# Two-layer graph network: another order on three engines, and rows spread by TensorE at the start

## The edit

On VectorE `p2_low` comes after the moments of the second layer norm, `shift(1)` comes ahead of `attention`, and the adjacency is turned one round earlier, after `finish`. On ScalarE `norm` comes ahead of `aT_high`, and the late first norms ahead of `y1_high`. On GpSimd `adjT_low` runs one round later, right behind `power(1)`, and no longer at the end of the round. The rows `aw`, `bv`, `bk`, `b3` are loaded once; TensorE multiplies them by a tile of ones, which spreads them (and sums the three rows of `bk`), and ScalarE copies the results to SBUF. Loads are issued in another order, the second and third convolution weights are cut a step later, and there are fewer filler transposes.

```diff
-BUSY_BEFORE, BUSY_BETWEEN, BUSY_SECOND, BUSY_TAIL = 19, 18, 19, 16
+BUSY_FIRST, BUSY_BEFORE, BUSY_BETWEEN, BUSY_TAIL = 11, 7, 8, 16
...
 # loads (sync engine)
-            sp.dma_start(aw_bc[:], aw.rearrange("(h d) o -> o h d", h=2).to_broadcast([P, 2, D]))\
-              .then_inc(score_weights_in, 16)
-            sp.dma_start(bv_bc[:], row(bv).to_broadcast([P, D])).then_inc(score_consts_in, 16)
+            sp.dma_start(aw_row[:], aw.rearrange("(o d) x -> o (d x)", o=1)).then_inc(score_rows_in, 16)
+            sp.dma_start(bv_row[:], row(bv)).then_inc(score_rows_in, 16)
...
+            sp.dma_start(bk_rows[:], bk).then_inc(bias_rows_in, 16)
+            sp.dma_start(b3_row[:], row(b3)).then_inc(bias_rows_in, 16)
...
 # GpSimd, one round
                 if b is not None:
                     power(1, b, k - LAG_B)
+                if b is not None and not second(i):
+                    adjT_low(b, (k - LAG_B) % ROUND)
                 if (n := LATE_NORMS.get(i)) is not None:
                     power(0, n, n)
-                if first(i):
-                    sum_biases()
...
-                if (n := here(i, 0)) is not None:
-                    adjT_low(n, k)
-                if first(i):
-                    gcn_weights_low()
+                if first(i):
+                    gcn_weights_low((0,))
+                if second(i):
+                    gcn_weights_low((1, 2))
+                    adjT_low(0, 0)
...
 # ScalarE, before the rounds
             first_norm(0, 0)
+            rows_copied()
...
+            def rows_copied():
+                act.wait_ge(score_rows_spread, 2)
+                act.activation(aw_bc[:].rearrange("p h d -> p (h d)"), bank_2[:], ACT.Copy).then_inc(score_rows_copied, 1)
+                act.activation(bv_bc[:], bank_T[:, 0:D], ACT.Copy).then_inc(score_rows_copied, 1)
+
+            def biases_copied():
+                act.wait_ge(bias_rows_spread, 2)
+                act.activation(bias_h[:], bank_3[:, 0:D], ACT.Copy).then_inc(bias_rows_copied, 1)
+                act.activation(bias_out[:], bank_3[:, D:2 * D], ACT.Copy).then_inc(bias_rows_copied, 1)
...
 # ScalarE, one round
-                if a is not None:
-                    aT_high(a, k)
                 if b is not None:
                     norm(b, kb)
+                if a is not None:
+                    aT_high(a, k)
                 if c is not None:
                     layer_result(1, c)
...
-                if a is not None:
-                    y1_high(a, k)
-                    adjT_high(a, k)
                 if (n := LATE_NORMS.get(i)) is not None:
                     first_norm(n, n % ROUND)
+                if second(i):
+                    gcn_weights_high((1,))
+                if a is not None:
+                    y1_high(a, k)
+                if second(i):
+                    gcn_weights_high((2,))
+                    adjT_high(0, 0)
+                if a is not None and not first(i):
+                    adjT_high(a, k)
...
 # VectorE, one round
-                    moments(1, b, kb, lambda: p2_low(a, k) if a is not None else None)
+                    moments(1, b, kb, lambda: None)
                     guard_variance(1, b, kb)
-                elif a is not None:
+                if a is not None:
                     p2_low(a, k)
-                if a is not None:
+                if second(i):
                     turn_adj(a, k)
-                if a is not None:
-                    attention(a, k)
                 if b is not None:
                     shift(1, b, kb)
+                if a is not None:
+                    attention(a, k)
...
                 if d is not None:
                     finish(d, kd)
+                if nxt is not None:
+                    turn_adj(nxt, kn)
...
 # TensorE
             pe.wait_ge(ident_made, 1)
+            keep_busy(BUSY_FIRST)
+            pe.wait_ge(row_ones_made, 1)
+            pe.wait_ge(score_rows_in, 16 * 2)
+            matmul(bank_2[:], ones[0:1, :], aw_row[:], True, True).then_inc(score_rows_spread, 1)
+            matmul(bank_T[:, 0:D], ones[0:1, :], bv_row[:], True, True).then_inc(score_rows_spread, 1)
             keep_busy(BUSY_BEFORE)
...
-                if second(i):
-                    keep_busy(BUSY_SECOND)
...
+                if first(i):
+                    pe.wait_ge(bias_rows_in, 16 * 2)
+                    matmul(bank_3[:, 0:D], ones[:], bk_rows[:], True, True).then_inc(bias_rows_spread, 1)
+                    matmul(bank_3[:, D:2 * D], ones[0:1, :], b3_row[:], True, True).then_inc(bias_rows_spread, 1)
```

More of the change, by code:

```diff
@@ L78, in gnn_kernel @@
         ab_bc = sb("ab_bc", [P, 1])
-        bk_bc = sb("bk_bc", [P, K, D])
+        aw_row = sb("aw_row", [1, 2 * D])
+        bv_row = sb("bv_row", [1, D])
+        bk_rows = sb("bk_rows", [K, D])
+        b3_row = sb("b3_row", [1, D])
+        ones = sb("ones", [K, P])
         scratch = sb("scratch", [P, 6, D])
@@ L83, in gnn_kernel @@
         c_sum = sb("c_sum", [P, 2])
-        bias_h = sb("bias_h", [P, G, D])
-        bias_part = sb("bias_part", [P, D])
-        bias_out = sb("bias_out", [P, G, D])
+        bias_h = sb("bias_h", [P, D])
+        bias_out = sb("bias_out", [P, D])
         bias_col = [sb(f"bias_col{n}", [P, C]) for n in range(2)]
@@ L165, in gnn_kernel @@
         score_consts_in = sem("score_consts_in")
-        biases_in = sem("biases_in")
+        score_rows_in, bias_rows_in = sem("score_rows_in"), sem("bias_rows_in")
+        row_ones_made = sem("row_ones_made")
+        score_rows_spread, bias_rows_spread = sem("score_rows_spread"), sem("bias_rows_spread")
+        score_rows_copied, bias_rows_copied = sem("score_rows_copied"), sem("bias_rows_copied")
+        columns_in = sem("columns_in")
         p2_weights_in = sem("p2_weights_in")
@@ L173, in gnn_kernel @@
         wva_made, bva_made, c_summed = sem("wva_made"), sem("bva_made"), sem("c_summed")
-        bias_h_made = sem("bias_h_made")
         k_weights_hi = sem("k_weights_hi")
@@ L265, in rows_seen, with each_graph @@
             return 16 * (P // SQUARE) * ((i - ON_TENSOR) // 2 + 1)
-        BIAS_LOADS = 1 + G + 2
+        def each_graph(row):
+            return row.rearrange("p (o d) -> p o d", o=1).to_broadcast([P, G, D])
         block = ctx.enter_context(nc.Block())
@@ L325, in _ @@
             load_adj_blocks(0, 0)
+            sp.dma_start(bk_rows[:], bk).then_inc(bias_rows_in, 16)
+            sp.dma_start(b3_row[:], row(b3)).then_inc(bias_rows_in, 16)
+            load_adj_blocks(1, 1)
             sp.dma_start(w_raw[:, K], W1.rearrange("(c p) d -> p c d", p=P)).then_inc(gcn_weights_in[0], 16)
[L327 to L331, removed]
             for n, b in enumerate((b1, b2)):
                 sp.dma_start(bias_col[n][:], b.rearrange("(c p) -> p c", p=P),
-                             allow_slow_non_contiguous=True).then_inc(biases_in, 16)
+                             allow_slow_non_contiguous=True).then_inc(columns_in, 16)
+            load_x(2)
             for n, w in ((1, W2), (2, W3)):
@@ L339, in one @@
             def one(i, k):
-                if first(i):
-                    load_x(2)
                 if (n := here(i, -3)) is not None:
@@ L360, in _ @@
         def _(pool):
+            pool.memset(ones[:], 1.0).then_inc(row_ones_made, 1)
             pool.memset(ident[:], 0.0).then_inc(ident_zero, 1)
@@ L391, in out_bias @@
                 if first(i):
-                    pool.wait_ge(biases_in, 16 * BIAS_LOADS)
+                    pool.wait_ge(bias_rows_copied, 2)
                 if after(i, 4):
                     pool.wait_ge(out_made, i - 3)
-                pool.tensor_tensor(x1b[k][:], x1[k % 2][:], bias_out[:], ALU.add).then_inc(x1b_made, 1)
+                pool.tensor_tensor(x1b[k][:], x1[k % 2][:], each_graph(bias_out[:]), ALU.add).then_inc(x1b_made, 1)
             def hT_low(i, k):
@@ L415, in k_weights_low, with gcn_weights_low @@
                 pool.tensor_tensor(lo, w_raw[:, n], plain(hi), ALU.subtract).then_inc(signal, 1)
-            def gcn_weights_low():
-                for n in range(K):
+            def gcn_weights_low(layers):
+                for n in layers:
                     pool.wait_ge(gcn_weights_hi, n + 1)
@@ L427, in _ @@
                 k_weights_low(2 + n, n, w_p01[0][:, :, cols], w_p01[1][:, :, cols], p01_weights_cut)
[L429 to L437, removed]
             def one(i, k):
@@ L587, in s3_high, with gcn_weights_high @@
                 act.activation(s3[0][:], s3_ps, ACT.Copy).then_inc(s3_hi, 1)
-            def gcn_weights_high():
-                for n in range(K):
+            def gcn_weights_high(layers):
+                for n in layers:
                     act.wait_ge(gcn_weights_in[n], 16)
@@ L597, in layer_result @@
                 if first(i):
-                    act.wait_ge(biases_in, 16 * BIAS_LOADS)
+                    act.wait_ge(columns_in, 16 * 2)
                 if after(i, 1):
@@ L613, in one @@
```

(41 more changed lines are left out.)

## The computation

```python
h = relu(layernorm(x))
# attention layer: three powers of a transition matrix
Xw = h @ Wv + bv
e  = leaky_relu((Xw @ aw[:d])[:, None, :] + (Xw @ aw[d:])[:, :, None] + ab, 0.2)
T  = adj * exp(e);  T = T / (sum(T, -1) + 1e-12)
H, Xk = 0, h
for k in range(3):
    H  = H + Xk @ Wk[k] + bk[k]
    Xk = T @ Xk
x = x + relu(H)
# three graph convolutions
h = relu(layernorm(x))
h = relu(adj @ (h @ W1) + b1)
h = relu(adj @ (h @ W2) + b2)
x = x + adj @ (h @ W3) + b3
```

## The kernel as it stood

| | |
|---|---|
| time, median of 3 runs | 866.6 us (865.77 to 868.97) |
| profiled execution | 867.2 us, span of the core 865.4 us |
| granted TensorE clock, mean | 0.996 of full speed |
| TensorE (PE) matmul busy | 846.4 us, 98% |
| VectorE (DVE) busy | 728.3 us, 84% |
| ScalarE (ACT) busy | 683.7 us, 79% |
| GpSimd (POOL) busy | 509.3 us, 59% |
| share of PE in the chain that ended last | 94% |

### One profiled run, no edit

The page is one execution under the profiler, slowest core; times in us unless marked ns, Lnnn a source line. Parts: engine busy times, 40 slices in busy tenths (PEclk is TensorE's granted clock), DMA queues, the critical chain, the costliest instruction groups (busy, mean ns, idle before and its releaser), DMA issues.

```text
span 865.4 us, 21032 instructions
## 1 busy us (share of the span) xinstructions
PE 846.4 (98%) x6236; PEld 794.7 (92%) x6236; DVE 728.3 (84%) x2001; ACT 683.7 (79%) x1671; POOL 509.3 (59%) x593
## 2 busy tenths in 40 slices
PE   6899999999999999999999999999999999999996
PEld 5799999999999999999999999999999999999995
DVE  4788888888888888888888888888888888888872
ACT  4688888888888888888888887887888888888773
POOL 3555655655655655665665665665665665665652
PEclk9999999999999999999999999999999999999999
DMA  8153343343343443443343344334334334334101
GB/s 201 35 119 80 98 99 84 97 97 82 99 97 81 101 95 82 100 96 87 96 95 91 93 94 94 89 94 93 91 94 98 87 92 100 84 94 99 45 25 37
DMA packets 245488, 78.19 MB, mean 90 GB/s; under 512 B 202368, under 2 KB 237312, under 8 KB 245376
## 3 DMA queue, kind: packets, MB, share of 16 engines
q1 hardware_dynamic: 244288, 75.81, 37.2%
q10 hardware_dynamic: 1088, 1.05, 0.4%
HBM read 44.04 MB, written 32.77 MB: 89 GB/s over the span
## 4 chain that ended last, share of the span: by engine, by line
PE 94%; DMA 1%; POOL 1%; issue 1%; DVE 1%; ACT 1%; SPq 0%; ACTq 0%; DVEq 0%; POOLq 0%
PE bank L950 45%; PE bank_p L950 35%; PE bank_turned L950 7%; PE bank_T L950 5%; PE bank_T L971 2%; DMA w_raw<-in_L_gnn_Wk 1%; POOL w_gcn_lo L420 0%; DMA h_blocks<-h_rows 0%; PE bank_p L1127 0%; POOL w_p_lo L415 0%; POOL rstd L376 0%; SPq L307 0%; SPq L286 0%; DVE y_full L767 0%; ACT y_full L604 0%
## 5 line engine op out<-in xcount | busy, mean ns | idle before, releaser
L385 POOL TENSOR_TENSOR y__lo<-y_full,y__hi 128x256 fp32r<-128x256 f32 x256 | 183.3, 736 | 159.6 <-ACT y_full L604 159.6
L376 POOL TENSOR_TENSOR rstd<-veps,minus_half 128x2 f32<-128x2 f32 x128 | 111.5, 871 | 180.2 <-DVE veps L682 174.0
L950 PE MATMUL bank_p<-w_p_hi,h0T_hi 128*128 128x258 f32 (+1 forms) x512 | 175.7, 359 | 1.0 <-ACT h0T_hi L502 0.7
L950 PE MATMUL bank_p<-w_p_lo,h0T_hi 128*128 128x258 f32 (+1 forms) x512 | 165.0, 338 | 0.0
L950 PE MATMUL bank_p<-w_p_hi,h0T_lo 128*128 128x258 f32 (+1 forms) x512 | 141.8, 338 | 0.0
L950 PE MATMUL bank<-w_gcn_hi,y__hi 128*128 128x256 f32 x512 | 130.9, 291 | 1.6 <-ACT y__hi L604 1.3
L950 PE MATMUL bank<-w_gcn_lo,y__hi 128*128 128x256 f32 x512 | 124.7, 279 | 0.0
L604 ACT ACTIVATE y__hi<-bank,bias_col 128x256 fp32r<-128x256 f32 x256 | 119.6, 467 | 3.0 <-PE bank L950 3.0
L604 ACT ACTIVATE y_full<-bank,bias_col 128x256 f32<-128x256 f32 x256 | 120.4, 470 | 0.0
L950 PEld LDWEIGHTS bank_p<-w_p_hi,h0T_hi 128*128 128x128 f32 x512 | 96.6, 189 | 7.1 <-ACT h0T_hi L502 0.9
L950 PEld LDWEIGHTS bank_p<-w_p_lo,h0T_hi 128*128 128x128 f32 x512 | 96.8, 189 | 5.8
(11 more groups left out here) (95 smaller groups left out, 2300.2 us busy)
## 6 DMA issues: line engine op xcount, KB each, us to landing
x_in<-in_x SPq DMA_DIRECT2D x64, 256.0 KB, 3.1
x_new<-x_out SPq DMA_DIRECT2D x64, 256.0 KB, 2.2
h_rows<-h SPq DMA_DIRECT2D x61, 256.0 KB, 2.0
h_blocks<-h_rows SPq DMA_DIRECT2D x244, 64.0 KB, 2.5
adj_blocks<-in_adj SPq DMA_DIRECT2D x256, 32.0 KB, 2.0
w_raw<-in_L_gnn_Wk ACTq DMA_DIRECT2D x3, 256.0 KB, 7.1
w_raw<-in_L_gnn_W SPq DMA_DIRECT2D x3, 256.0 KB, 6.2
bk_bc<-in_L_gnn_bk SPq DMA_DIRECT2D x1, 384.0 KB, 5.9
```

The costliest lines, as they stand in the source:

```text
L376: pool.tensor_tensor(rstd[n][k % 2][:], veps[n][k % 2][:], minus_half[:], ALU.pow)\
L385: pool.tensor_tensor(y[n][1][:, c], y_full[n][:, c], plain(y[n][0][:, c]), ALU.subtract)\
L950: return pe.matmul(dst, stationary, moving, start=start, stop=stop, skip_group_check=True)
```

## Forecast, written ahead of the run

The prediction took TensorE to set the time. From 866.6 us it took 16 us for the middle pairs and 5 us for the start, giving 845.6, say 846 us, range 835 to 858 us.

## Measured

New time over old: 0.9722, so faster.

The changed kernel takes 842.9 us (841.56 to 844.56), the one before 866.9 us in the runs beside it. The ratio is 0.9722, 95% interval 0.9693 to 0.975: faster by 24 us, inside the stated range.

What follows compares the result with a forecast made beforehand.

Steps and rivals of the forecast that it cites:

- 16 us for the middle: Gain over 60 pairs from y__lo no longer arriving late: 0.27 us a pair, not 0.40.
- TensorE is the bound, but loses time in pieces too short to be listed: TensorE busy 846.4 of 865.4 us, no listed waits from 100 to 800 us, yet losing 0.40 us a pair.
- 0.24 us for the first late operand and 0.16 for the second: Loss per pair at the low matmuls of the two products with a late y__lo operand, 0.40 us together.
- bring the second `y__lo` forward by 0.4 us: Early statistics and the norm ahead of aT_hi bring forward the layer result that the second y__lo waits for.
- aT_hi then arrives just as TensorE asks for it, which costs 0.13 us a pair: aT_hi about 0.5 us later, just when TensorE asks for it, so 0.27 us a pair counted, not 0.40.
- The start saves 5 us: Net at the start: 19 fillers, a norm's wait and broadcast loads go; score rows through TensorE and ScalarE cost time.
- aT_hi comes later than thought, and TensorE stalls 0.45 us in every pair: Strongest other way: stall ahead of the attention product eats both gains, 871 us; chance of slower 0.05.

## Review

### Why the prediction was right in sum and wrong in its parts

**The main cause.** In every pair of the middle TensorE lost 0.39 us because `y__lo`, made by GpSimd, came a little late for the last four matmuls of two products. Three moves of the order mend it: on GpSimd `adjT_lo` one round later, on ScalarE the norm ahead of `aT_hi` (the swap), on VectorE the shift ahead of the attention weights `alpha`, with the steps that make room for it. With these three alone, and the start left as it was, the kernel took 843.75 us against 866.62; with the start changed too, 842.9. A pair went from 12.945 to 12.553 us, and the idle time of the weight loads ahead of those matmuls, from 100 to 800 us, from 13.1 us to nothing.

**Luck in the sum.** The prediction counted 16 us for the middle and 5 us for the start. The middle gave 23 and the start nothing that can be measured. The first term was 7 us too small and the second 5 us too large; that they nearly cancel, so that 846 us stands beside the 842.9 measured, is luck.

**"TensorE is the bound, but loses time in pieces too short to be listed": right about the loss, not quite about the list.** The waits of the matmuls list none from 100 to 800 us, since the matmuls overlap (0.28 us each, 0.12 us apart), and the loss showed as 0.75 us against 0.62 for the same four matmuls. But the waits of the weight loads do name GpSimd's `y__lo`, with 5.3 us in 30 waits.

**"0.24 us for the first late operand and 0.16 for the second": right in sum, 0.39 us measured, but the two are not separate prices.** GpSimd's move alone saved 0.20 us a pair (12.748), ScalarE's and VectorE's moves together 0.25 (12.694), all three 0.39. Where the second `y__lo` is late, the pair is a closed cycle: attention sum, residual, statistics, norm, layer result, second `y__lo`, and then TensorE's way to the next attention sum. In all four kernels of that kind the pair is the chain from the attention sum to the second `y__lo` plus 4.6 us. Before the change a chain of 8.35 us goes with a pair of 12.945; with GpSimd's move alone 8.11 with 12.748; with VectorE's moves alone 8.33 with 12.908; with everything but ScalarE's swap 8.37 with 12.984. GpSimd's move alone shortened the chain by a road that the prediction did not have: its first `y__lo` no longer runs beside VectorE's residual `x`, which fell from 903 to 692 ns. The forecast that ScalarE's and VectorE's moves bring the second `y__lo` forward by 0.4 us was about right: with these two the chain was 7.88 us, 0.47 shorter. All three make it 7.75 us; then both operands are in time, and the weight loads wait for no `y__lo`.

**"aT_hi then arrives just as TensorE asks for it, which costs 0.13 us a pair": mis-sized.** This is the term that made 16 us out of 24. `aT_hi` ended 5.46 us after the attention sum instead of 5.06 (means from 100 to 800 us), near the 0.5 us forecast, and it does come late for its weight load, by 10.2 us in all over 55 pairs, but the matmuls ahead of it are still streaming: the first two and the next two matmuls of that product start 0.26 us apart, 0.24 before. The price was about 0.02 us a pair.

**"The start saves 5 us": wrong; it saved nothing that can be measured.** With the three moves and the old start, TensorE's round 3 began at 51.17 us; with the new start as well, at 51.44:

```profile
51.17 0.28 PE L952 MATMUL bank_p<-w_p_hi,h0T_hi 128*128 128x258 f32 x1
```

```profile
51.44 0.28 PE L968 MATMUL bank_p<-w_p_hi,h0T_hi 128*128 128x258 f32 x1
```

The terms were there, but the time was spent again, as the traces have it (no run took these apart). The filler goes, and the attention product of round 1 starts at 25.39 instead of 26.91 us. But in round 0 the products that spread the biases and ScalarE's two copies of them now stand ahead of the first score transposes, which start at 16.29 instead of 14.04 us. And now it is the work itself that runs at a lowered clock. Stretches at the start, before the change (busy of each engine with counts, granted clock, DMA share, GB/s):

```profile
10.00:20.00 10.00, 7.84 (x46) 6.69 (x44) 6.10 (x23) 4.17 (x11) 4.10 (x5) 0.93 0.94 185
20.00:30.00 10.00, 7.59 (x47) 7.27 (x48) 6.08 (x15) 6.33 (x15) 6.36 (x7) 0.83 0.35 69
```

and after it:

```profile
10.00:20.00 10.00, 9.10 (x37) 7.58 (x36) 7.75 (x23) 4.67 (x12) 4.12 (x4) 0.85 0.59 164
20.00:30.00 10.00, 6.45 (x39) 5.22 (x38) 7.36 (x25) 5.51 (x13) 1.93 (x2) 0.98 0.00 1
```

The granted clock was lowest from 20 to 30 us before, where the filler of round 1 stood, and from 10 to 20 us after, where the first 512-column products start 0.43 us apart; in a full-speed stretch of the same kernel it is 0.23. From 17.03 to 20.44 us eight such steps took 3.41 us, where eight at 0.23 are 1.84. In the timeline of TensorE after the change, at the start:

```profile
17.46 0.63 PE L968 MATMUL bank_p<-w_p_hi,h0T_hi 128*128 128x512 f32 x1
17.89 0.63 PE L968 MATMUL bank_p<-w_p_lo,h0T_hi 128*128 128x512 f32 x1
...
29.21 0.39 PE L968 MATMUL bank_p<-w_p_lo,h0T_hi 128*128 128x512 f32 x1
29.44 0.39 PE L968 MATMUL bank_p<-w_p_hi,h0T_lo 128*128 128x512 f32 x1
```

Then the low part of the second pair's `h0T` is 0.63 us late behind VectorE's statistics, and in round 2 TensorE waits 1.34 us for `h0T_hi`, ahead of which ScalarE now cuts the two weights that were put off (0.62 and 0.61 us). The first convolution begins 0.67 us earlier than before (35.38 against 36.05 us), the products of round 2 at 39.01 against 39.05.

**"aT_hi comes later than thought, and TensorE stalls 0.45 us in every pair": a real danger, and it came true with one move alone.** With ScalarE's swap by itself TensorE's matmuls waited 0.41 us a pair for `aT_hi`, and the kernel took 890.4 us against 866.6. With VectorE's moves beside it the norm can start earlier, and `aT_hi` behind it comes late for its weight load only.

**The moves need each other.** VectorE's moves alone gave 3 us (865.0 beside 868.2), ScalarE's swap alone cost 24, GpSimd's and VectorE's moves without the swap, with the new start, gave nothing (869.8 beside 868.2), all three gave 23. With VectorE's new order, GpSimd's `adjT_lo` meets `alpha`, which lasts 0.69 us instead of 0.43. With `aT_hi` first on ScalarE, that delay goes on into the norm and the cycle. With the norm first it does not show: in the pair around 410 us after the change `alpha` ended at 410.00 us, and `aT_hi` began at 410.43, right behind the norm.

### What to carry to other kernels

An engine that is busy for 100% can still lose 3%: compare the durations of the same group where its operand was early and where it was late, and look at the idle time and the waits of the weight loads. When a small wait recurs in every round, follow it round until it comes back to where it began; if it closes and nothing else takes longer, its length is the time of a round, and only what shortens it counts. A step off the chain can still shorten it, as GpSimd's did by no longer running beside the residual. Test moves of an order together as well as alone: here one alone cost 24 us and was needed for the 23 that all three gave.

### What the runs showed of the hardware

A late operand costs more than its lateness. Before the change the second `y__lo` ended at 412.06, its matmuls started at 412.12, about 0.05 us later than the spacing of 0.12 us would have had it, and the four then took 0.57 us up to the next start instead of 0.45.

Steps of VectorE get longer beside steps of GpSimd, in pairs that can be told from the timeline. The residual `x`, with two inputs in SBUF, took 903 ns on average where it met GpSimd's `y__lo`, and 692 ns where it did not; `alpha`, also with two, 425 ns without and 687 ns beside `adjT_lo`. GpSimd's step, which had started first, did not get longer: `adjT_lo` took 733 ns on average before the change and 737 beside `alpha`. A step with one input in PSUM was not slowed: before the change `m_lo` took 0.69 us while GpSimd was busy with `h0T_lo` all the time, and `p_lo`, of the same shape, took 0.69 us while GpSimd had nothing to do (from 405.01 to 407.51 us):

```profile
399.17 1.29 POOL L403 TENSOR_TENSOR h0T_lo<-h0T_full,h0T_hi 128x512 fp32r<-128x512 f32 x1
```

```profile
399.61 0.69 DVE L659 TENSOR_TENSOR m_lo<-bank_turned,m_hi 128x512 fp32r<-128x512 f32 x1
406.38 0.69 DVE L659 TENSOR_TENSOR p_lo<-bank_p,p_hi 128x512 fp32r<-128x512 f32 x1
```

The Trainium skill, SBUF — State Buffer, section Who interferes with whom, says that a VectorE instruction with two SBUF inputs contends with a GpSimd instruction that reads SBUF, and that the order of issue decides which of the two is held up. The durations here agree with that; no run moved one such pair apart on purpose and nothing else.
